# Loads of w1 and w2 from the start, three places for rows of x, and evictions ahead of dequantization in a two-FFN kernel

### Which function is being tuned?

```python
x = x + 0.5 * ffn(layernorm(x))      # w = qweight * scales + scaled_zeros;  x @ w.T + bias
x = x + attn(layernorm(x))           # gelu(x @ ((w1.T @ w2.T) * sparse_mask) + b2), exact gelu
x = x + 0.5 * ffn(layernorm(x))      # the same packed weights
# x: 8192 x 4096 f32; qweight: 4096 x 32 x 128 int32 (0..15); scales, zeros per (output, group)
# w1, w2, sparse_mask: 4096 x 4096 f32; the mask is a narrow band about the diagonal
```

### Which lines change?

On GpSimd's queue w2 for the first stripes no longer waits for the last normalized row. x rows of the first layernorm get three places, in the half of `hT` that holds row blocks 4 to 7 and in the last chunks of `wring`, none in the buffers of w1 and w2. TensorE transposes all eight row blocks before the first pair, with stripes 0 to 2 among them; each later place has one stripe, the very last two. At the seam to attention the loads of chunks 64 and 65 stand ahead of rows 1 and 2, and dequantization 64 comes after the first two evictions. In FFN2 the first chunks are loaded ahead of the scales, and only some of the dequantizations come before the evictions of a block.

```diff
-        GEN_N[_ob, _p] = (0, 0, 1, 1)[_p] if _ob == 0 else (1, 1, 1, 2)[_p]
+        GEN_N[_ob, _p] = 2 if (_ob, _p) == (6, 3) else 1
-_s = 0
+_s = 3
...
+XPLACE = [0, 1, 2, 0, 1, 2, 1, 2]
+XNTH = [XPLACE[:_j].count(XPLACE[_j]) for _j in range(NJ)]
...
-    xrow = at("xrow", 2 * D, F32, 4, dyn)
+    xrow = [at("xrow0", D, F32, 4, 8320 + 32768), at("xrow1", D, F32, 4, 8320 + 49152),
+            at("xrow2", D, F32, 4, 8320 + 65536 + 20480)]
...
 # sync: x rows and chunks interleaved
             xrow_load(0)
+            xrow_load(1)
             sz_load(0)
-            xrow_load(1)
             q_load(0)
+            xrow_load(2)
+            xrow_load(3)
             q_load(1)
-            xrow_load(2)
+            xrow_load(4)
...
             for ob in range(7):
                 B = ob + 1
-                sz_load(B)
                 q_load(8 * B)
                 q_load(8 * B + 1)
+                sz_load(B)
...
             row_load(0)
+            q_load(64)
             row_load(1)
+            q_load(65)
+            sz_load(8)
             row_load(2)
-            sz_load(8)
-            q_load(64)
-            q_load(65)
...
                 if ob < 7:
+                    q_load(8 * B)
+                    q_load(8 * B + 1)
                     sz_load(B)
-                    for i in range(4):
-                        q_load(8 * B + i)
+                    q_load(8 * B + 2)
+                    q_load(8 * B + 3)
 # gpsimd
             w1_load(0)
-            mask_load(0)
-
-            g.wait_ge(ln_norm, NORM[1, 7] + 1)
             w2_load(1)
             w2_load(2)
             w2_load(3)
+            mask_load(0)
             w1_load(1)
 # tensor
-            transposes(1, 0)
-            transposes(1, 1)
-            for i in range(4):
-                slots("f1", 0, 0, (0, 1), True, False, (8 * i, 8 * i + 8), 1)
-                transposes(1, 2 + i)
-            slots("f1", 0, 0, (2, 3), False, False, lnl=1)
+            for j in range(4):
+                transposes(1, j)
+            gen(0)
+            transposes(1, 4)
+            transposes(1, 5)
+            gen(1)
             transposes(1, 6)
             transposes(1, 7)
...
+            gen(2)
+            for p in range(4):
+                slots("f1", 0, 0, (2 * p, 2 * p + 1), p == 0, p == 3, lnl=1)
+                for S in GEN_AFTER[0, p]:
+                    gen(S)
 # vector, at the seam and in FFN2
-            dequant(64)
             evict_f1(7, 0)
             ln_front(2, 0)
             ln_norm_row(2, 0)
             evict_f1(7, 1)
             ln_front(2, 1)
+            dequant(64)
...
-                if ob < 7:
-                    for i in range(7):
-                        dequant(B + i)
+                ahead = min(2 + 2 * ob, 7) if ob < 7 else 0
+                for i in range(ahead):
+                    dequant(B + i)
                 for j in range(8):
                     evict_f2(ob, j)
                 if ob < 7:
-                    dequant(B + 7)
+                    for i in range(ahead, 8):
+                        dequant(B + i)
```

More of the change, by code:

```diff
@@ L161, in build_nc @@
     cst_ms = sem1("cst_ms")
-    xr_ld = semn("xr_ld", 2)
+    xr_ld = semn("xr_ld", 3)
     sz_ld = sem1("sz_ld")
@@ L276, in xrow_load @@
             def xrow_load(j):
[L277 to L280, removed]
+                if XNTH[j] > 0:
+                    before = max(i for i in range(j) if XPLACE[i] == XPLACE[j])
+                    sync.wait_ge(ln_norm, NORM[1, before] + 1)
+                sync.dma_start(out=xrow[XPLACE[j]][:],
+                               in_=xp[j * 128:(j + 1) * 128, :]).then_inc(xr_ld[XPLACE[j]], 16)
             def x_load(ob, j):
@@ L317, in _ @@
             xrow_load(0)
+            xrow_load(1)
             sz_load(0)
-            xrow_load(1)
             q_load(0)
+            xrow_load(2)
+            xrow_load(3)
             q_load(1)
-            xrow_load(2)
+            xrow_load(4)
             q_load(2)
+            xrow_load(5)
             q_load(3)
-            xrow_load(3)
+            xrow_load(6)
             q_load(4)
+            xrow_load(7)
             q_load(5)
-            xrow_load(4)
+            for j in range(4):
+                x_load(0, j)
             q_load(6)
             q_load(7)
[L331 to L335, removed]
             for ob in range(7):
                 B = ob + 1
-                sz_load(B)
                 q_load(8 * B)
                 q_load(8 * B + 1)
+                sz_load(B)
                 x_load(ob, 4)
@@ L681, in ln_norm_row @@
                         v.wait_ge(pe_tr, TRB[1, j - 2] + 4)
-                    src = xrow[:, (j % 2) * D:(j % 2) * D + D]
+                    src = xrow[XPLACE[j]][:]
                     out = hrow[:, h0:h0 + D]
@@ L752, in _ @@
             ln1(1)
+            evict_t(1, 0)
+            ln1(2)
+            evict_t(1, 1)
             dequant(0)
-            evict_t(1, 0)
+            ln1(3)
+            evict_t(1, 2)
             dequant(1)
-            evict_t(1, 1)
-            ln1(2)
+            ln1(4)
+            evict_t(1, 3)
             dequant(2)
-            evict_t(1, 2)
+            mask_gen(0)
+            ln1(5)
+            evict_t(1, 4)
             dequant(3)
-            ln1(3)
+            ln1(6)
+            evict_t(1, 5)
             dequant(4)
-            evict_t(1, 3)
+            mask_gen(1)
+            ln1(7)
+            evict_t(1, 6)
             dequant(5)
-            ln1(4)
+            evict_t(1, 7)
             dequant(6)
-            evict_t(1, 4)
-            ln1(5)
+            mask_gen(2)
             dequant(7)
[L770 to L779, removed]
             for ob in range(7):
                 B = 8 * (ob + 1)
-                if ob > 0:
-                    dequant(B)
+                dequant(B)
                 for p in range(4):
@@ L788, in _ @@
                         dequant(B + 3)
-                    if ob > 0 or p >= 2:
-                        evict_f1(ob, 2 * p)
-                        evict_f1(ob, 2 * p + 1)
+                    evict_f1(ob, 2 * p)
+                    evict_f1(ob, 2 * p + 1)
                     if p < 3:
@@ L858, in ln1_stats @@
             def ln1_stats(j):
-                s.wait_ge(xr_ld[j % 2], 16 * (j // 2 + 1))
+                s.wait_ge(xr_ld[XPLACE[j]], 16 * (XNTH[j] + 1))
                 if j >= 2:
                     s.wait_ge(pe_tr, TRB[1, j - 2] + 4)
-                x = xrow[:, (j % 2) * D:(j % 2) * D + D]
+                x = xrow[XPLACE[j]][:]
                 h = hrow[:, (j % 2) * D:(j % 2) * D + D]
@@ L931, in _ @@
             root(1, 1)
[L932 to L936, removed]
-                evict_t(1, j)
[L938 to L945, removed]
+            for j in range(6):
+                evict_t(1, j)
+                ln1_stats(j + 2)
+                root(1, j + 2)
+                if j == 3:
+                    store_gen(0)
+            store_gen(1)
             evict_t(1, 6)
             evict_t(1, 7)
+            store_gen(2)
             for ob in range(7):
                 for p in range(4):
-                    if ob > 0 or p >= 2:
-                        square_f1(ob, 2 * p)
-                        square_f1(ob, 2 * p + 1)
+                    square_f1(ob, 2 * p)
+                    square_f1(ob, 2 * p + 1)
                     for S in GEN_AFTER[ob, p]:
```

### What does the profiler show before the change?

The page is one execution under the profiler, slowest core; times in us unless marked ns, Lnnn a source line. Parts: engine busy times, 40 slices in busy tenths (PEclk is TensorE's granted clock), DMA queues, the critical chain, the costliest instruction groups (busy, mean ns, idle before and its releaser), DMA issues.

```text
span 1808.7 us, 18780 instructions; the slowest of 8 cores (1773.4 to 1808.7 us)
## 1 busy us (share of the span) xinstructions
PE 1357.6 (75%) x6944; PEld 652.7 (36%) x6944; DVE 831.0 (46%) x811; ACT 256.0 (14%) x439; POOL 61.6 (3%) x117
## 2 busy tenths in 40 slices
PE   0447739749659489398497288786783999999999
PEld 0223315315225144154153144444331444444444
DVE  2553252443332332524336344435565767675761
ACT  3445000000000000000000055545300000000000
POOL 1000001000000000000000000000000000000000
PEclk9767969869889789699598566876896999999999
DMA  8576969979969969899788523321356675667561
GB/s 238 176 236 141 187 172 220 223 177 205 212 177 211 230 168 218 192 209 216 193 183 244 174 93 152 152 93 47 140 182 223 200 244 205 228 199 241 199 232 47
DMA packets 80280, 338.24 MB, mean 187 GB/s; under 512 B 9472, under 2 KB 14480, under 8 KB 52544
## 3 DMA queue, kind: packets, MB, share of 16 engines
q1 hardware_dynamic: 43776, 207.64, 35.5%
q0 software_dynamic: 13376, 77.88, 25.4%
q10 hardware_dynamic: 23040, 51.52, 7.6%
HBM read 353.57 MB, written 51.51 MB: 224 GB/s over the span
## 4 chain that ended last, share of the span: by engine, by line
PE 45%; DMA 29%; DVE 11%; issue 7%; ACT 6%; SPq 1%; DVEq 0%; ACTq 0%
DMA qring<-qw 17%; PE psb L488 13%; PE psb L554 10%; DMA x_d<-xpc 10%; DVE qring L639 5%; PE psg L554 5%; PE ptr L554 5%; PE psg L508 4%; PE psb L522 4%; DVE wring L650 3%; PE ptr L458 2%; PE psb L471 2%; ACT hrow L866 1%; ACT hrow L864 1%; ACT hT L879 1%
## 5 line engine op out<-in xcount | busy, mean ns | idle before, releaser
L488 PE MATMUL psb<-wring,hT 128*128 128x512 bf16 x2048 | 507.3, 410 | 221.8 <-DVE wring L650 221.6
L639 DVE TENSOR_TENSOR qring<-qring,s_sb 128x2048 f32<-128x2048 int32 x128 | 292.9, 2289 | 466.7 <-DMA qring<-qw 466.7
L488 PEld LDWEIGHTS psb<-wring,hT 128*128 128x128 bf16 x2048 | 206.2, 103 | 518.3 <-issue 318.0
L650 DVE TENSOR_TENSOR wring<-qring,z_sb 128x2048 bf16<-128x2048 f32 x128 | 293.5, 2293 | 21.9 <-DVE qring L639 20.4
L554 PE MATMUL psb<-wring,hT 128*128 128x512 bf16 x1024 | 241.8, 386 | 0.0
L458 PE MATMUL ptr<-ident_bf,hrow 128*128 128x128 bf16 x768 | 76.9, 272 | 159.6 <-DVE hrow L693 89.9
L508 PE MATMUL psg<-w2t,w1t 128*128 128x400 bf16 (+4 forms) x1408 | 181.4, 290 | 13.9 <-DMA w1t<-w 12.1
L508 PEld LDWEIGHTS psg<-w2t,w1t 128*128 128x128 bf16 x1408 | 124.9, 99 | 71.6 <-issue 23.2
L890 ACT ACTIVATE junk<-xpc 128x512 bf16<-128x512 f32 x56 | 35.3, 630 | 764.1 <-DVE xpc L713 761.5
L554 PEld LDWEIGHTS psb<-wring,hT 128*128 128x128 bf16 x1024 | 98.5, 99 | 124.4 <-issue 13.2
L458 PEld LDWEIGHTS ptr<-ident_bf,hrow 128*128 128x128 bf16 x768 | 64.3, 124 | 174.9 <-issue 173.2
(11 more groups left out here) (56 smaller groups left out, 485.7 us busy)
## 6 DMA issues: line engine op xcount, KB each, us to landing
qring<-qw SPq DMA_DIRECT2D x128, 1024.0 KB, 8.6
w1t<-w POOLq DMA_DIRECT2D x32, 1024.0 KB, 21.6
w2t<-w POOLq DMA_DIRECT2D x32, 1024.0 KB, 13.7
xrow<-xp SPq DMA_DIRECT2D x8, 2048.0 KB, 12.8
x_d<-row ACTq DMA_DIRECT2D x8, 2048.0 KB, 6.6
ypc<-x_d SPq DMA_DIRECT2D x64, 256.0 KB, 9.0
y_out<-ypc ACTq DMA_DIRECT2D x64, 256.0 KB, 2.5
xpc<-xn SPq DMA_DIRECT2D x56, 256.0 KB, 14.1
```

The source lines that it names most:

```text
L488: ins = t.matmul(psb[gs[k] % 4][:], hTc(j, c), wch(m, c % 4), start=False, stop=(c == NC - 1))
L639: v.tensor_tensor(qf, qi, s_sb[:].unsqueeze(1).to_broadcast([128, 4, 512]), op=ALU.mult).then_inc(dq_mul, 1)
L650: v.tensor_tensor(wring[:, w0:w0 + 2048].rearrange("p (c o) -> p c o", o=512), qf, z_sb[:].unsqueeze(1).to_broadcast([128, 4, 512]), op=AL ...
```

### How long did it take before?

| | |
|---|---|
| time, median of 3 | 1875.72 us (1812.46 to 1944.81) |
| time of the profiled execution | 1810.49 us |
| its span, slowest core | 1808.7 us |
| spans of the cores | 1773.4 to 1808.7 us |
| TensorE (matmul) busy | 1357.6 us, 75% |
| VectorE busy | 831.0 us, 46% |
| ScalarE busy | 256.0 us, 14% |
| queue q1 (SyncE's loads) | 207.64 MB, 35.5% of 16 engines' span |
| queue q0 (w1, w2, mask, band) | 77.88 MB, 25.4% of 16 engines' span |

### Did it help?

Change in run time: -3.7%.

| | before | after |
|---|---|---|
| ratio of the times | | 0.9629, 95% interval 0.9596 to 0.9661 |
| profiled execution | 1810.49 us | 1742.82 us |
| spans of its cores | 1773.4 to 1808.7 us | 1716.9 to 1741.0 us |
| median of all runs | 1844.09 us (10) | 1741.77 us (10) |

The ratio is that of undisturbed runs; the medians also hold runs in which one die of the chip was slower, so they are not divided here. The profiled executions differ by 67.7 us, where 95 were forecast.

What follows compares the result with a forecast made beforehand. The prediction took FFN1's rounds to be bound by transfers. It summed 45 us in FFN1, 22 at the seam to attention and 28 in FFN2 to 95 us off 1810.49, forecasting 1716 us, between 1672 and 1768.

Steps and rivals of the forecast that it cites:

- 45 us in FFN1: Later rounds of FFN1: five carry four stripes instead of five, each giving 9 us through the store-and-load chain, 45 us.
- 22 us at the seam to attention: Seam to attention: reordering takes about 22 us off TensorE's 33.3 us wait; the row and the band still must land.
- 28 us in FFN2: Block 0 of FFN2: TensorE's longest wait, 34.3 us behind seven dequantizations, shrinks to some 6 us, giving 28 us.
- 9 of the 14.4 us of transfer: A later FFN1 round with one stripe less: 14.4 us less DMA, of which 9 come through the chain.
- nothing for the head: Head of FFN1: all rows transposed first, w1 and w2 against x and packed weights, no net gain.
- My 265 us: End of the first round of FFN1: claimed to stay near 265 us as before.

### Why was the prediction right in direction and wrong in size?

The prediction was 95 us less than 1810.49, made of 45 us in FFN1, 22 us at the seam to attention and 28 us in FFN2. The profiled executions differ by 67.7 us, and the ratio of the times is 0.9629 (0.9596 to 0.9661).

**The main cause: transfers moved into time in which the DMA engines were idle.** FFN1 was bound by transfers in its rounds (DMA share 0.89, TensorE busy 90.59 of 126 us) but not in its head, the time up to the first pairs. With w1 and w2 loaded from the start, the DMA share of the head rose from about two thirds (0.66 between 50 and 130 us, 0.67 over the first 163) to 0.95 over the first 163 us, three of the band's stripes were made there and two more in the first round, and the rounds fell from 124.4 to 110.1 us. The part in FFN1 alone, with both later seams as before, gave a ratio of 0.9716, about three quarters of the whole gain. With only w1 and w2 held back again, and the stripes per round as before, rounds took 123.1 us and the last stripe ended at 958.7 us, as in the kernel before (959.0), though the x rows kept their new places and all rows were still transposed first. With half the bytes of w1 and w2 and all matmuls, rounds fell further to 95.9 us. So the gain in FFN1 is the idle transfer time, not the new order of TensorE's work. On core 3 the DMA share from the start to the last stripe was 0.84 of 959 us before and 0.87 of 915 us after: about the same DMA time in 44 us less. The Trainium skill, "Perfetto Trace Analysis", section "Optimization Strategy", says that a kernel with several regimes may gain when these are interleaved; this case's 0.66 against 0.89 in head and rounds, and the 124.4 us that became 110.1, agree.

**FFN1, forecast 45 us: right as a sum, wrong in both its parts.** I took 9 of the 14.4 us of transfer that I counted for a stripe to come through in each of five rounds, and nothing for the head, whose first round I had end near 265 us as before. A round got 14.3 us shorter, about the whole of a stripe's transfer: in one round of each kernel the two stores and two loads on the chain shortened from 65.6 to 49.2 us, and with half the bytes of w1 and w2 what was left of them, one store and two loads, took 8.4 to 8.8 us each: they slow with the traffic of w1 and w2 beside them. How much of the 14.3 us is the stripe's transfer alone is not shown: with half the bytes and all matmuls, each stripe's worth of transfer gave only 7.1 us. The head in turn cost 29.3 us, which is the term that I had put at nothing: the first round ended at 238.5 us where it had ended at 209.2. My 265 us was not the end of the first round but nearly that of the next round's first pair (267.4 us before, mean of six cores). That pair ended at 292.6 us after the change, and at 268.5 with only w1 and w2 held back. So the loss comes with the early w1 and w2 and the stripes in the head; the new order of x and transposes alone ends the first round later, at 223.1 us, and has made that up by then. Issue to landing of a 2 MB row of x took 12.8 us in the median before (first line), 30.9 us after (second) and 14.5 us with w1 and w2 held back and x in its new places (third):

```profile
xrow<-xp SPq DMA_DIRECT2D x8, 2048.0 KB, 12.8
```

```profile
xrow<-xp SPq DMA_DIRECT2D x8, 2048.0 KB, 30.9
```

```profile
xrow<-xp SPq DMA_DIRECT2D x8, 2048.0 KB, 14.5
```

75 us gained in the rounds and 29 lost in the head make the 45.6 us by which the last stripe came sooner. The agreement with 45 is luck: the rounds gave 30 us more than I booked and the head cost 29 us that I did not book. The Trainium skill, "DMA: Bandwidth & Descriptors", section "Queues, rings and completion order", says that each DMA engine goes round-robin, packet by packet, between the queues that have work; the medians agree in that a row lands later beside the early w1 and w2, but they do not show the order of the packets.

**The seam to attention, forecast 22 us, measured about 12.** The failing step was to book 22 of TensorE's 33.3 us of wait as if only the row and the band would still have to land. The dequantization of chunk 64 was moved behind two evictions but not behind the eviction of the first transposed row; there it waited for the zeros, which landed 26.8 us after their issue, and held TensorE for 22.0 us in place of the 33.3 before. With it moved behind the eviction of the second transposed row, the stage was 9.6 us shorter by the trace, and the next wait was the band. That gain shows in the trace but is too small for the measured times.

**FFN2, forecast 28 us, measured 10: the largest miss.** The failing step was to take TensorE's longest wait, 34.3 us on the slowest core, as loss that the order of evictions caused. It was a debt to the supply of dequantized chunks: in its first blocks FFN2 uses them about as fast as they come, and in the long wait VectorE's dequantizations, which stood ahead of the evictions, caught up. With the evictions first, half of that shortage comes back in pieces, 10.9 to 30.6 us on each core (mean 16.7, before 31.4). From the end of FFN2's block 0 to the end of its block 4 the kernel took 267.3 us before and 261.2 after, and 236.7 without the loads of scales and zeros for blocks 1 to 7 (means of the six cores whose matmul records are complete in each execution). So these loads were what held the supply: without them TensorE's waits fell to 2.4 us in the mean, and FFN2 took 477.4 us instead of 499.5. Scales and zeros have one buffer, so their load can't start before the last dequantization of the block before, and VectorE stood 53.8 us in seven waits for them on the slowest core. The run took their bytes away along with the wait, so how much a second buffer alone would give is not shown. Nor is it shown which of FFN2's two new orders, the first chunks ahead of the scales or the evictions ahead of most dequantizations, gave the 10 us: they were only put back together.

### What carries over to other kernels?

Look at the DMA share stage by stage: if one stage is near 0.9 and another near two thirds, moving loads from the one to the other can be worth about their transfer time (here 14.3 us a round for a stripe's 14.4), less what the loads of the idle stage lose by sharing (here 29.3 of 75 us). A long wait behind a reordered step is worth its length only if what it waited for could have come sooner; count the supply (chunks per block against the time of a block, with every wait of the dequantizing engine) before you book it. When you move a step off the critical path, follow its engine's program to the next thing on the path, and see that the step is behind that too.

### What did the runs show that I had not expected?

A stripe less took 14.3 us off a round, about its 14.4 us of transfer, although the DMA share stood at 0.89 and not at 1: the stores and loads on a round's chain slow with the traffic beside them (65.6 us in one round before, 49.2 after), and so they bind before the engines are full. With half the traffic the share was 0.68, and two stripes' worth of bytes gave about what one stripe with its matmuls had given (14.2 us).

The 512 KB of scales and zeros a block, against 8 MB of packed weights as they count at the destination, cost FFN2 22 us. Their load could start only after the last dequantization of the block before, and VectorE's waits for them, 53.8 us, point to that late start as the cause; but the run took away both the bytes and the wait, so the two are not parted.
